# The low half of x, subtracted by VectorE instead of GpSimd, in a linear-attention block

## What was changed

The subtraction that makes the low half of x moves from GpSimd's program into VectorE's. In the output phase it stands behind the output addition (`finish`) of a chunk, one chunk later than the normalisation that it belongs to; the one of the last chunk stands behind the third low half of k of the next image. After the set-up GpSimd runs nothing.

```diff
--- before.py
+++ after.py
@@ -258,22 +258,6 @@
             nc.gpsimd.partition_all_reduce(rall[:, :], rrm[:, :], P, bass.bass_isa.ReduceOp.max
                                            ).then_inc(s_rall, 1)
 
-            def split_lo(b, j, slot, buf):
-
-                pool.wait_ge(s_xhi, b * NCH + j + 1)
-                nc.gpsimd.tensor_tensor(xsp[:, slot, j, 1], xn[:, buf], xsp[:, slot, j, 0], ALU.subtract
-                                        ).then_inc(s_xlo, 1)
-
-
-            pool.wait_ge(s_xlo, 1)
-            for j in range(1, NCH):
-                split_lo(0, j, 0, j % 2)
-            with pool.Fori(1, B) as b:
-                with pool.Fori(0, NCH // 2) as i:
-                    split_lo(b, 2 * i, b & 1, 0)
-                    split_lo(b, 2 * i + 1, b & 1, 1)
-
-
         @block.scalar
         def _(act):
 
@@ -551,6 +535,12 @@
                                            gmean[:, h:h + 1], grstd[:, h:h + 1], ALU.subtract, ALU.mult)
                 last.then_inc(s_xn, 1)
 
+            def split_lo(b, j, slot, buf):
+
+                dve.wait_ge(s_xhi, b * NCH + j + 1)
+                V.tensor_tensor(xsp[:, slot, j, 1], xn[:, buf], xsp[:, slot, j, 0], ALU.subtract
+                                ).then_inc(s_xlo, 1)
+
             def k_lo(b, t, slot):
 
                 dve.wait_ge(s_khi, b * NP + t + 1)
@@ -584,9 +574,13 @@
                 for t in range(1, 4):
                     k_lo(b, t, t % 2)
                     if first:
-                        normalise(0, EARLY + t - 1, 0, (EARLY + t - 1) % 2)
+                        j = EARLY + t - 1
+                        split_lo(0, j - 1, 0, (j - 1) % 2)
+                        normalise(0, j, 0, j % 2)
                     elif t == 1:
                         normalise(b, NCH - 1, slot, 1)
+                    elif t == 2:
+                        split_lo(b, NCH - 1, slot, 1)
 
                 def pair(i, n):
                     k_lo(b, 2 * i + 4 + n, n)
@@ -600,7 +594,9 @@
                     for n in range(2):
                         pair(0, n)
                         j = EARLY + 3 + n
+                        split_lo(0, j - 1, 0, (j - 1) % 2)
                         normalise(0, j, 0, j % 2)
+                    split_lo(0, NCH - 1, 0, 1)
                 with dve.Fori(1 if first else 0, NCH // 2) as i:
                     for n in range(2):
                         pair(i, n)
@@ -641,6 +637,8 @@
                     q_lo(b, j + 1, 1, 1 - odd)
                     denominators(b, j, 1)
                     finish(b, j - 1, slot)
+                    if prepare:
+                        split_lo(b + 1, j - 1, other, 1 - odd)
 
                 with dve.Fori(0, NCH // 2 - 1) as i:
                     chunk(2 * i + 1, 1)
@@ -649,6 +647,7 @@
                 denominators(b, NCH - 1, 1)
                 finish(b, NCH - 2, slot)
                 if prepare:
+                    split_lo(b + 1, NCH - 2, other, 0)
                     k_lo(b + 1, 0, 0)
                 finish(b, NCH - 1, slot)
 
@@ -678,6 +677,7 @@
             normalise(0, 1, 0, 1)
             projection()
             split_weights(1, wqh, wql)
+            split_lo(0, 1, 0, 1)
             k_lo(0, 0, 0)
             normalise(0, 2, 0, 0)
             vectors()
```

## The program it belongs to

```python
def _L0_conv_ref(x, w_qkv, w_proj, bn_gamma, bn_beta, bn_mean, bn_var):
    B, C, H, W = x.shape          # 16, 256, 64, 64
    N = H * W
    xf = x.reshape(B, C, N)
    qkv = jnp.einsum('oc,bcn->bon', w_qkv, xf)
    qkv = qkv.reshape(B, C, 3, N).transpose(0, 3, 1, 2)
    q = jax.nn.relu(qkv[..., 0])
    k = jax.nn.relu(qkv[..., 1])
    v = jnp.concatenate([qkv[..., 2], jnp.ones((B, N, 1), dtype=xf.dtype)], axis=-1)
    kv = jnp.einsum('bnc,bnv->bcv', k, v)
    out = jnp.einsum('bnc,bcv->bnv', q, kv)
    out = out[..., :-1] / (out[..., -1:] + EPS)
    y = jnp.einsum('oc,bcn->bon', w_proj, out.transpose(0, 2, 1))
    scale = bn_gamma / jnp.sqrt(bn_var + BN_EPS)
    y = (y - bn_mean[:, None]) * scale[:, None] + bn_beta[:, None]
    return y.reshape(B, C, H, W)

x = x + _L0_conv_ref(_gn(x), ...)   # _gn: 32 groups, no scale or shift
```

## Where the time went without the edit

| | |
|---|---|
| time, median of 3 runs | 1582.55 us (1582.29 to 1583.21) |
| span of the profiled execution | 1580.6 us |
| TensorE matmul busy | 1520.4 us (96%) |
| VectorE busy | 1149.1 us (73%) |
| ScalarE busy | 804.1 us (51%) |
| GpSimd busy | 274.7 us (17%) |
| chain that ended last | TensorE 58%, issue 17%, VectorE 16%, DMA 4% |
| from one chunk's first low half of q to the next one's, at 771.46, 777.81, 784.37, 790.72, 797.30 us | 6.35 to 6.58 us |
| TensorE's work of such a chunk where it runs without a gap | 6.12 us |
| one image, from output phase to output phase | about 98 us |

### Its profile

How to read it: one execution, slowest core, us unless ns; L and a number is a source line. 1 busy time by engine, 2 the same in 40 slices (tenths; PEclk the granted TensorE clock), 3 DMA queues, 4 the chain that set the end, 5 groups by cost and what they waited for, 6 DMA issues and landing times.

```text
span 1580.6 us, 40846 instructions
## 1 busy us (share of the span) xinstructions
PE 1520.4 (96%) x11992; PEld 1186.5 (75%) x11992; DVE 1149.1 (73%) x2211; ACT 804.1 (51%) x1480; POOL 274.7 (17%) x134
## 2 busy tenths in 40 slices
PE   4999999999999999999999999999999999999998
PEld 3768778687786877768677786877868778687776
DVE  7787686867769677696776868677686776967635
ACT  2555454545545455554555545555454554555543
POOL 1221120211203112021220302113031120312200
PEclk8999999999999999999999999999999999999999
DMA  6747173572736628275471744717366272663502
GB/s 195 151 107 184 55 189 103 132 187 48 190 81 159 159 70 195 53 183 136 98 186 47 190 116 121 187 49 187 93 146 173 66 185 68 165 154 80 133 0 107
DMA packets 337517, 202.57 MB, mean 128 GB/s; under 512 B 271456, under 2 KB 271712, under 8 KB 337504
## 3 DMA queue, kind: packets, MB, share of 16 engines
q1 hardware_dynamic: 336144, 202.15, 51.7%
q10 hardware_dynamic: 1360, 0.27, 0.1%
HBM read 68.16 MB, written 67.11 MB: 86 GB/s over the span
## 4 chain that ended last, share of the span: by engine, by line
PE 58%; issue 17%; DVE 16%; DMA 4%; DVEq 3%; SPq 2%; ACT 0%; ACTq 0%
PE ps L748 7%; PE ps L749 6%; PE ps L750 6%; PE ps L729 6%; PE ps L730 6%; PE ps L731 6%; DVE work L562 5%; DVE xs L577 4%; DVE xn L550 4%; PE ps L770 3%; PE ps L771 3%; PE ps L772 2%; PE ps L760 2%; PE ps L759 2%; PE ps L758 2%
## 5 line engine op out<-in xcount | busy, mean ns | idle before, releaser
L264 POOL TENSOR_TENSOR xsp<-xn,xsp 128x1024 f32 (+1 forms) x127 | 273.7, 2155 | 1202.9 <-ACT xsp L299 1202.8
L326 ACT ACTIVATE work<-ps,rden 128x256 f32<-128x256 f32 x512 | 214.6, 470 | 318.0 <-DVE rden L571 316.9
L557 DVE SCALAR_TENSOR_TENSOR klo<-ps,khi 128x512 f16<-128x512 f32 x256 | 176.8, 691 | 225.9 <-ACT khi L306 225.3
L550 DVE TENSOR_SCALAR xn<-xs,gmean,grstd 128x512 f32 (+1 forms) x254 | 297.8, 1213 | 26.1 <-issue 25.8
L306 ACT ACTIVATE khi<-ps 128x512 f16<-128x512 f32 x256 | 152.6, 596 | 312.6 <-PE ps L731 312.6
L770 PE MATMUL ps<-mt,work 128*128 128x257 f16 x1024 | 279.5, 273 | 28.7 <-DVE work L562 25.6
L729 PE MATMUL ps<-wkh,xsp 128*128 128x256 f16 x1024 | 280.0, 273 | 8.6 <-DVE xsp L676 8.4
L748 PE MATMUL ps<-xt,khi 128*128 (+1 forms) x1024 | 279.7, 273 | 5.4 <-DVE klo L557 5.2
L771 PE MATMUL ps<-mt,work 128*128 128x257 f16 x1024 | 280.8, 274 | 0.0
L750 PE MATMUL ps<-xt,klo 128*128 (+1 forms) x1024 | 280.6, 274 | 0.0
L731 PE MATMUL ps<-wkh,xsp 128*128 128x256 f16 x1024 | 280.1, 274 | 0.0
(11 more groups left out here) (94 smaller groups left out, 1743.9 us busy)
## 6 DMA issues: line engine op xcount, KB each, us to landing
xs<-in_x SPq DMA_DIRECT2D x128, 512.0 KB, 3.6
out<-xs SPq DMA_DIRECT2D x128, 512.0 KB, 2.8
xt<-xsp SPq DMA_TRANSPOSE x128, 4.9
work<-in_L_conv_w_qkv SPq DMA_DIRECT2D x1, 768.0 KB, 4.9
work<-in_L_conv_w_proj ACTq DMA_DIRECT2D x1, 256.0 KB, 5.1
bn<-in_L_conv_bn_gamma ACTq DMA_DIRECT2D x1, 1.0 KB, 7.1
bn<-in_L_conv_bn_beta ACTq DMA_DIRECT2D x1, 1.0 KB, 8.4
bn<-in_L_conv_bn_mean ACTq DMA_DIRECT2D x1, 1.0 KB, 9.4
```

The lines of the kernel that those rows point to most:

```text
L264: nc.gpsimd.tensor_tensor(xsp[:, slot, j, 1], xn[:, buf], xsp[:, slot, j, 0], ALU.subtract).then_inc(s_xlo, 1)
L550: last = V.tensor_scalar(xn[:, buf, h, :], xs[:, slot, h, bass.ds(j * CH, CH)], gmean[:, h:h + 1], grstd[:, h:h + 1], ALU.subtract, ALU.mult)
```

## Timing with the edit

Slower: a run takes 2.2% more time than it did.

The changed kernel takes 1617.45 us (1614.39 to 1620.94), the kernel before 1582.44 us: a ratio of 1.0222, 95% interval 1.0205 to 1.0238. It is 35 us slower. The profiled execution has a span of 1619.2 us, 38.6 us above that of before.

A forecast was written before the change was run, and what follows sets the result against it. TensorE was taken to bound most of the kernel, VectorE the output chunks. Per image 3.0 us gained less 1.2 us returned gave 1.8 us, over 15 images 27 us: 1556 us forecast, range 1544 to 1572 us.

The forecast's parts named there:

- TensorE waited for VectorE in the output chunks: Output chunks: VectorE's turn of 6.5 us exceeds TensorE's 6.12; the change brings it to about 5.8.
- GpSimd's overlap: Output chunks: normalisation takes 2.80 us beside GpSimd's 2.13 us subtraction, 0.99 alone; removing it saves 1.8 us per chunk.
- TensorE's 1.5 us wait at the phase's end: Before the last chunk's output: TensorE waits 1.51 us for the low half of q, 25.6 us in all; this goes.
- The subtraction on VectorE: VectorE's added work per chunk: about 1.15 us for both halves in one instruction.
- What comes back at an image's end: Subtractions of chunks 5 and 6 delay keys, the first low half of k and the last output addition: 1.2 us.
- Net gain of an image: Each of 15 images gains 1.8 us net, 27 us in all.
- the output chunks gained: Output chunks: the 1.5 us wait and five gaps of 0.3 us go, 3.0 us for each of 15 images.
- The part up to the first image's output phase: First image gains nothing: keys phase trades 1.3 us of contention for 1.15 of work; its start may lose 1 us.
- The step that failed: Image's end: 1.2 us of delays to keys, sums and output was the only price counted; the DMA-issuing queue had no term.
- The prediction's strongest way to a slower kernel: Image's end: subtractions delay keys, sums and following chunk by over 3 us an image, about 1588 us; slower by over 0.2%: 0.07.

## Looking back

### Why the prediction was wrong

- That TensorE waited for VectorE in the output chunks, and that GpSimd's overlap was the cause: right. The normalisation fell from 2.80 to 1.00 us and the chunk from 6.5 to 6.12 us, and TensorE's 1.5 us wait at the phase's end went. The Trainium skill, "SBUF — State Buffer", section "Who interferes with whom", says that a `tensor_scalar` of VectorE can run in a mode that takes the pair of ports shared with GpSimd, and that whichever of the two issues first keeps the pair for a whole instruction while the other is blocked. The rows agree: the subtraction began 0.07 us before the normalisation and took 2.13 us, of which the normalisation lost 1.8.
- The subtraction on VectorE, estimated at 1.15 us: it took 1.22 us. Right enough.
- What comes back at an image's end, forecast as 1.2 us: 1.46 us. Net gain of an image, forecast as 1.8 us: where nothing else interferes it is 1.2 us (96.32 to 95.09 us with the subtraction of each image's first chunk alone moved ahead of the output addition, and 96.33 to 95.16 us in the changed kernel's last image, which waits for no load). Mis-sized by 0.6 us an image, 9 us in all: with the 1.46 us added back the output chunks gained some 2.7 us, forecast as 3.0. The part up to the first image's output phase gained nothing, as said, but lost 2.4 us, not 1: TensorE waited 6.4 us there for low halves of k instead of 4.7, and the granted clock fell to 0.50 for 3.4 us.
- The step that failed is a term that the sum put at nothing. The prediction took the delays at the image's end, 1.2 us, as the only price of standing behind the output addition. It followed TensorE and VectorE and left out who else waits for the low half of x: the queue that issues transposes, stores and loads one after the other. That queue had little to spare: 64 us from the first transpose to the last load, and some 4 us from there to the statistics of the next image on VectorE. Counted from the copy of `kxt` (the turned sums, copied once an image just before the output phase), the load issued at 77.5 us could be used at about 81.5, and the statistics came at 81.4; in three images of the kernel before they already waited for it, 0.5, 0.6 and 2.4 us. For TensorE some 1.5 us were left: the load landed at about 81.1 us, and an image of 96.3 us is held up only by a landing later than 82.7 (13.65 us before the next copy). The change moved it by 3 us. The page of the profile before showed DMA at a busy share of half and 4% of the chain, which hides how near this serial queue was to deciding.

The main cause of the measured 35 us: the first low half of the next image now waits for an output addition, so the queue starts 3 us later, its last load of x is issued 80.6 us behind the copy of `kxt` instead of 77.5, and VectorE waits for it 3.7 to 4.6 us in 14 of 16 images, with a low half of k that TensorE needs standing behind. The image is then timed by the load, at 97.4 us or more instead of 96.3, and the faster output chunks only lengthen the wait. In the 27 images, of three kernels, that wait so and show no fall of the granted clock, the next copy of `kxt` comes 13.62 to 13.68 us after the last load has landed, wherever between 82.5 and 84.5 us that is. Holding back the queue's start by the same 3 us in the kernel before, with nothing else changed, moved the last load to 80.2 us and cost 14 us (1596.94 us). In the changed kernel, moving only the first subtraction of each image ahead of the output addition gave back 51 us (1566.37 us against 1617.45). Moving only the statistics behind the next low halves of k gave back 42 us (1575.38 us), but there the last load also came 1.8 us earlier, for a reason that is open, and this alone could account for nearly all of it.

The sum, from the spans between copies of `kxt`: the 14 images in which the load is late take 37.3 us more than before. The three without a fall of the clock take 97.4 to 98.0 us instead of 96.3, about 1.4 us more, which is 20 us over all 14. The 11 with a fall take 1.6 us on top, 17.6 us, so nearly half of the loss is the clock's. The part up to the first copy costs 2.4 us (83.70 against 81.31 us), the last image gives 1.2 us back. That is 38.5 of the 38.6 us between the two profiled spans; by the medians the loss is 35 us. That the late load makes the clock fall is read from the traces and was not tested by itself. Between the first and the last image's output phase, a fall stands only in the two traces in which TensorE waits 1.9 us or more behind the late load: this one, and that of the changed kernel with a longer pause between the queue's load and its next transpose, 4 images of 14.

The prediction's strongest way to a slower kernel was that the subtractions at the image's end delay keys and sums by over 3 us an image, about 1588 us. It was the wrong one: those delays were 1.46 us, and the kernel became slower by the loads.

### What to carry to other kernels

Before work is moved behind another wait, list every consumer of its result, the DMA-issuing queue above all, and look at what stands behind that consumer. A queue in which each transfer waits for the one before is an engine of its own: take its time from first to last issue and compare with when the data is needed, not its busy share. And look at what stands behind a wait for data that is wanted much later: here a low half of k that TensorE needed at once stood behind the wait for the next image's last load, and each image became as long as the load was late. With the statistics put behind the next low halves of k, the image's length no longer followed the landing of the load.

### What the runs showed of the hardware

The time that the queue takes to issue the same transpose is not fixed. The first one of an image, after a longer pause, took about 2.0 us. One issued 1.64 us after a load mostly took 2.9 to 3.2 us in the kernel before and in the changed one (median 3.10, from 2.45 to 3.36), and 2.88 us (median) in the changed kernel with its statistics moved. In the kernel before, 0.23 us more between load and transpose cut it to a median of 1.97 us, with some still at 3.0, and the loop from 8.3 to 7.6 us; in the changed kernel the same 0.23 us left the median at 2.98 us. What decides it is open.

A TensorE that waited for one low half of k lost 1.5 to 1.7 us more where the granted clock fell to 0.50 behind the wait. In the changed kernel it fell in 11 images of 14, all with waits of 1.9 to 2.8 us. With the longer pause in the queue's loop it fell in 4 of the 8 images with waits of 2.0 to 2.6 us and in none of the 6 with 0.8 to 1.9 us, and in the kernel before with the queue's start held back in none of 14 with 0.4 to 1.7 us.
